# Attention maxima carried in a spare column of the token-major queries

**Profile.** How to read it: one execution, slowest core, us unless ns; L and a number is a source line. 1 busy time by engine, 2 the same in 40 slices (tenths; PEclk the granted TensorE clock), 3 DMA queues, 4 the chain that set the end, 5 groups by cost and what they waited for, 6 DMA issues and landing times.

```text
span 579.6 us, 10979 instructions
## 1 busy us (share of the span) xinstructions
PE 477.7 (82%) x3850; PEld 385.9 (67%) x3850; DVE 424.9 (73%) x1150; ACT 298.9 (52%) x693; POOL 144.6 (25%) x135
## 2 busy tenths in 40 slices
PE   1699989899598886695996996899678988999687
PEld 1377767667476765474774775777577777887676
DVE  7486765666965888878778778787488898884644
ACT  1566866767642223654654664675445726538230
POOL 5100100000620031233033033010262633634500
PEclk9889999999787978597897897899888999999898
DMA  6400000000000000000000000000000000000000
GB/s 197 165 2 20 1 17 4 2 18 0 1 1 2 1 14 6 0 2 19 1 2 19 3 0 0 0 1 1 2 1 0 1 2 18 2 2 17 1 17 21
DMA packets 6090, 8.41 MB, mean 15 GB/s; under 512 B 2081, under 2 KB 3745, under 8 KB 5921
## 3 DMA queue, kind: packets, MB, share of 16 engines
q1 hardware_dynamic: 6048, 7.87, 4.1%
HBM read 6.82 MB, written 1.05 MB: 14 GB/s over the span
## 4 chain that ended last, share of the span: by engine, by line
PE 42%; DVE 31%; issue 15%; ACT 6%; POOL 4%; DVEq 0%; POOLq 0%; ACTq 0%
PE bank L699 5%; PE bank L671 4%; PE bank L710 4%; PE bank L867 4%; PE bank L686 3%; DVE negm L1260 3%; DVE XH L1143 3%; PE bank L696 3%; PE bank L719 2%; DVE TH L1556 2%; DVE QK L1154 2%; PE bank L811 2%; PE bank L813 2%; PE bank L812 2%; DVE wide L1440 2%
## 5 line engine op out<-in xcount | busy, mean ns | idle before, releaser
L1260 DVE TENSOR_REDUCE negm<-bank 128x4 bf16<-128x512 f32 x128 | 87.3, 687 | 26.9 <-PE bank L686 25.6
L970 ACT ACTIVATE P<-bank 128x512 f32<-128x512 f32 x128 | 76.6, 598 | 57.9 <-PE bank L699 54.9
L699 PE MATMUL bank<-QT,KD 128*128 128x128 f32 x512 | 85.8, 292 | 0.0
L686 PE MATMUL bank<-KD,QT 128*128 128x512 f32 x128 | 68.1, 538 | 18.4 <-DVE QT L1170 11.1
L699 PEld LDWEIGHTS bank<-QT,KD 128*128 128x128 f32 x512 | 71.0, 201 | 0.0
L710 PE MATMUL bank<-P,V 128*32 128x128 f32 x1024 | 56.1, 292 | 0.4
L696 PE MATMUL bank<-MT,sel 128*128 128x128 bf16 x512 | 52.5, 227 | 0.0
L671 PE MATMUL bank<-ident,QK 128*128 128x128 f32 x256 | 43.6, 327 | 10.3 <-issue 5.0
L811 PE MATMUL bank<-wqkv_hi,QK 128*128 128x384 f32 x128 | 48.8, 381 | 3.5 <-DVE wide L1438 3.1
L671 PEld LDWEIGHTS bank<-ident,QK 128*128 128x128 f32 x256 | 37.2, 172 | 13.9 <-DVE QK L1154 7.2
L812 PE MATMUL bank<-wqkv_lo,QK 128*128 128x384 f32 x128 | 45.5, 355 | 0.0
(11 more groups left out here) (196 smaller groups left out, 1034.4 us busy)
## 6 DMA issues: line engine op xcount, KB each, us to landing
CT<-ctx_dram SPq DMA_DIRECT2D x8, 256.0 KB, 3.1
wide<-wqkv_dram SPq DMA_DIRECT2D x1, 1536.0 KB, 6.6
X<-x_dram SPq DMA_DIRECT2D x4, 256.0 KB, 5.3
out_dram<-X SPq DMA_DIRECT2D x4, 256.0 KB, 2.0
wmo<-wmo_dram SPq DMA_DIRECT2D x1, 512.0 KB, 7.0
wkv<-wkv_dram SPq DMA_DIRECT2D x2, 128.0 KB, 3.2
w_int<-wg_dram SPq DMA_DIRECT2D x1, 192.0 KB, 5.4
w_int<-wu_dram SPq DMA_DIRECT2D x1, 192.0 KB, 5.1
```

Source lines behind the costliest of these rows:

```text
L686: nc.tensor.matmul(bank[S_BANK[n % 2]][:], QT[:, s, t, :], KD[:, s, t].rearrange("p j k -> p (j k)"), start=True, stop=True).then_inc(L.s_ ...
L699: i = nc.tensor.matmul(dst[:, j * S:(j + 1) * S], KD[:, s, t, j, :], QT[:, s, t, :], start=False, stop=True, skip_group_check=True)
L970: nc.scalar.activation(P[:, n % PRING, :], bank[ST_BANK[n % 2]][:], ACT.Exp, scale=SCORE_SCALE)\
L1260: V_.tensor_reduce(negm[:, s, 4 * t:4 * t + 4], bank[S_BANK[n % 2]][:].rearrange("p (j k) -> p j k", j=4), AX, ALU.max, negate=True).then_ ...
```

**Old kernel.**

| what | value |
|---|---|
| median of 3 runs | 583.28 us (580.65 to 585.38) |
| profiled execution, its own time | 581.42 us |
| its span | 579.6 us |
| first cross attention, 60 to 140 us: busy PE / DVE / ACT | 73.5 / 52.9 / 55.7 of 80 us, granted clock 1.00 |
| second cross attention, 260 to 380 us: busy PE / DVE / ACT | 100.4 / 96.8 / 68.8 of 120 us, granted clock 0.87 |

**Task.**

```python
def _L0_xattn_ref(query, key, value, Wq, Wk, Wv, Wo):
    N_HEAD = 16                       # D = 8
    q = (query @ Wq.T).reshape(B, T, H, D).transpose(0, 2, 1, 3)
    k = (key @ Wk.T).reshape(B, T, H, D).transpose(0, 2, 1, 3)
    v = (value @ Wv.T).reshape(B, T, H, D).transpose(0, 2, 1, 3)
    att = jnp.einsum('bhqd,bhkd->bhqk', q, k) * scale
    att = jax.nn.softmax(att, axis=-1)
    y = jnp.einsum('bhqk,bhkd->bhqd', att, v)
    return y.transpose(0, 2, 1, 3).reshape(B, T, C) @ Wo.T
...
x = x + _L0_xattn_ref(_layernorm(x, axis=-1), ctx_1024, ctx_1024, ...)
```

**Change tried.** The selector matrix, its construction, the bf16 matmuls and the DVE transposes go. DVE writes the maxima into one column (part 3, column 0 of 8) of each head's query block in QK4, where the keys hold a 1. Once the four maxima reductions of a sequence are done, PE turns the query blocks of the sequence again (4 transposes into SIDE bank 6) and ACT copies them over QT, so that the key-major product has the maxima in it. Part 3 was the fourth of the pairs (low query by low key), which is no longer computed; the low parts are written once and not twice. For the next group POOL clears the column. The second turn takes a SIDE bank for a while, so the first layer's projections and turns stand at other units and wait for its copy (`qm_moved`).

```diff
-                 "turn": (7, 10, 14, 17), "move1": (7, 11, 14, 17), "move2": (8, 12, 15, 18)},
+        WHEN = ({"stats": 0, "var": 0, "xh": 1, "xt": 3, "project": (3, 5, 7, 12), "lo": (3, 5, 8, 13),
+                 "turn": (8, 10, 14, 17), "move1": (8, 11, 14, 17), "move2": (9, 11, 15, 18)},
...
             for n in range(UNITS if has_next else UNITS + TILES + LAG):
-                if (n + 2) % TILES == 0 and of(n + 2):
-                    group, unit = of(n + 2)
-                    step_mt(group, unit // TILES)
                 step_scores(of(n + AHEAD), of(n))
...
                     (step_o, step_on, step_out, step_add)[phase](group, unit // TILES)
+                if (n + 2) % TILES == 0 and of(n + 2):
+                    group, unit = of(n + 2)
+                    step_qm(group, unit // TILES)
                 for step, *which in side.get(n, ()):
...
+            def clear_max(L, g, s):
+                pool.wait_ge(L.qm_ps, GROUP * (g - 1) + s + 1)
+                nc.gpsimd.tensor_tensor(QK4[:, s, 0, :, MAX_ROW, 0].bitcast(F32R), mhalf[:, 0:H], mhalf[:, 0:H], ALU.subtract).then_inc(L.q_clear, 1)
...
                     def turn(s):
+                        if s == 1:
+                            qm_moved(GROUP * g)
+                        if s == (2 if layer == 0 else 3):
+                            qm_moved(GROUP * g + 1)
...
                         if t == 0:
-                            pe.wait_ge(L.mt_sb, GROUP * g + s + 1)
-                        for j in range(4):
-                            nc.tensor.matmul(dst[:, j * S:(j + 1) * S], sel[:, 4 * t + j, :], MT[:, s, :],
-                                             start=(j == 0), stop=False, skip_group_check=True)
+                            pe.wait_ge(L.qm_sb, GROUP * g + s + 1)
                         for j in range(4):
                             i = nc.tensor.matmul(dst[:, j * S:(j + 1) * S], KD[:, s, t, j, :], QT[:, s, t, :],
-                                                 start=False, stop=True, skip_group_check=True)
+                                                 start=True, stop=True)
...
+                def step_qm(g, s):                                   # PE
+                    pe.wait_ge(L.max_done, UNITS * g + TILES * (s + 1))
+                    ...
+                    for t in range(TILES):
+                        i = nc.tensor.transpose(bank[SIDE[0]][:, t * S:(t + 1) * S], heads_block(s, 0, t), ident[:])
+                    i.then_inc(L.qm_ps, 1)
...
+                def step_qm(g, s):                                   # ACT
+                    act.wait_ge(L.qm_ps, GROUP * g + s + 1)
+                    nc.scalar.copy(QT[:, s].rearrange("p t q -> p (t q)"), bank[SIDE[0]][:]).then_inc(L.qm_sb, 1)
...
             def split_lo(s, src):
                 for w in range(2):
-                    i = V_.tensor_tensor(parts(s, w, 1), twice(src[w]), QK4[:, s, w, :, 0:1, :].broadcast_to([128, H, 2, D]),
-                                         ALU.subtract)
+                    i = V_.tensor_tensor(lo_part(s, w), src[w].rearrange("p (h d) -> p h d", d=D), QK4[:, s, w, :, 0, :], ALU.subtract)
...
-                        V_.tensor_reduce(negm[:, s, 4 * t:4 * t + 4], bank[S_BANK[n % 2]][:].rearrange("p (j k) -> p j k", j=4),
+                        V_.tensor_reduce(QK4[:, s, 0, 4 * t:4 * t + 4, MAX_ROW, 0].bitcast(F32R), bank[S_BANK[n % 2]][:].rearrange("p (j k) -> p j k", j=4),
                                          AX, ALU.max, negate=True).then_inc(L.max_done, 1)
-                def step_mt(g, s):                                   # DVE
-                    dve.wait_ge(L.max_done, UNITS * g + TILES * (s + 1))
-                    wait(dve, L.st_ps, UNITS * g + TILES * (s - GROUP + 1))
-                    for i in range(4):
-                        r = slice(32 * i, 32 * i + 32)
-                        last = V_.transpose(MT[r, s, r], negm[r, s, :])
-                    last.then_inc(L.mt_sb, 1)
...
-            V_.tensor_copy(sel[:], rows_of[:].unsqueeze(2).broadcast_to([128, H, 128])).then_inc(selectors, 1)
```

More of the change, by code:

```diff
@@ L73, in build @@
         ident = sb("ident", [128, 128])
-        rows_of = sb("rows_of", [128, H])
-        sel = sb("sel", [128, H, 128], BF16)
         causal = sb("causal", [128, 128])
@@ L118, in build @@
         V = sb("V", [128, GROUP, H, 32])
-        negm = sb("negm", [128, GROUP, 32], BF16)
-        MT = sb("MT", [128, GROUP, S], BF16)
         P = sb("P", [128, PRING, 4 * S])
@@ L181, in build @@
         const_in = sem("const_in")
-        selectors = sem("selectors")
         w0_in, wf_in, w1_in, wm_in = (sem(n) for n in ("w0_in", "wf_in", "w1_in", "wm_in"))
@@ L219, in __init__ @@
                 self.max_done = sem(f"{layer}_max_done")
-                self.mt_sb = sem(f"{layer}_mt_sb")
+                self.qm_ps = sem(f"{layer}_qm_ps")
+                self.qm_sb = sem(f"{layer}_qm_sb")
+                self.q_clear = sem(f"{layer}_q_clear")
                 self.st_ps = sem(f"{layer}_st_ps")
@@ L312, in _ @@
             load_x(0)
-            for dst, n in ((ident, "ident"), (rows_of, "rows_of")):
-                sp.dma_start(dst[:], a[n]).then_inc(const_in, 16)
+            sp.dma_start(ident[:], a["ident"]).then_inc(const_in, 16)
             for dst, n in ((wq[0], "wq0"), (wkv[0], "wkv0"), (wo[0], "wo0")):
@@ L343, in _, with hi_parts, lo_part, heads_block @@
             sp.wait_ge(stored, 16 * GROUPS)
-        def parts(s, w, lo):
-            v = QK4[:, s, w].rearrange("p h (a b) d -> p h a b d", a=2)
-            return (v[:, :, lo, :, :] if w == 0 else v[:, :, :, lo, :]).bitcast(F32R)
+        MAX_ROW = 3
+        def hi_parts(s, w):
+            return QK4[:, s, w, :, 0:2 + w:1 + w, :].bitcast(F32R)
+        def lo_part(s, w):
+            return QK4[:, s, w, :, 2 - w, :].bitcast(F32R)
+        def heads_block(s, w, t):
+            return QK4[:, s, w, 4 * t:4 * t + 4].rearrange("p h a d -> p (h a d)")
         def k_block(s, j):
@@ L361, in wait, with skip, core @@
                 engine.wait_ge(semaphore, value)
-        def core(g, step_scores, step_mt, step_pv, step_o, step_on, step_out, step_add, side):
+        def skip(*_):
+            pass
+        def core(g, step_scores, step_pv, step_o, step_on, step_out, step_add, step_qm, side):
             has_prev = not isinstance(g, int) or g > 0
@@ L390, in core @@
                     (step_o, step_on, step_out, step_add)[phase](group, unit // TILES)
+                if (n + 2) % TILES == 0 and of(n + 2):
+                    group, unit = of(n + 2)
+                    step_qm(group, unit // TILES)
                 for step, *which in side.get(n, ()):
                     step(*which)
-        WHEN = ({"stats": 0, "var": 0, "xh": 1, "xt": 3, "project": (3, 4, 5, 6), "lo": (3, 4, 5, 7),
-                 "turn": (7, 10, 14, 17), "move1": (7, 11, 14, 17), "move2": (8, 12, 15, 18)},
+        WHEN = ({"stats": 0, "var": 0, "xh": 1, "xt": 3, "project": (3, 5, 7, 12), "lo": (3, 5, 8, 13),
+                 "turn": (8, 10, 14, 17), "move1": (8, 11, 14, 17), "move2": (9, 11, 15, 18)},
                 {"stats": 0, "var": 0, "xh": 1, "xt": 2, "project": (3, 4, 4, 5), "sum": (3, 4, 4, 5), "newton": 6,
@@ L414, in side_steps, with first_steps @@
             return side
-        def first_steps(layer, prepare, done=(), step_scores=None, step_mt=None):
+        def first_steps(layer, prepare, done=(), step_scores=skip, step_qm=skip):
             side = side_steps(layer, -1, lambda g: {n: f for n, f in prepare(g).items() if n not in done})
@@ L421, in first_steps @@
                 ahead = n + AHEAD - UNITS
-                if ahead >= 0 and step_scores:
-                    if (n + 2) % TILES == 0 and n + 2 >= UNITS:
-                        step_mt(0, 0)
+                if ahead >= 0:
                     step_scores((0, ahead), None)
+                if n + 2 == UNITS:
+                    step_qm(0, 0)
                 for step, *which in side.get(n, ()):
@@ L453, in build @@
         ROUTE_SHIFT = 0
-        def skip(*_):
-            pass
         def of_group(t, g):
@@ L520, in _ @@
             nc.gpsimd.memset(mhalf[:], -0.5).then_inc(fills, 1)
-            nc.gpsimd.memset(negm[:], 0.0).then_inc(F.x_done, 1)
-            nc.gpsimd.memset(MT[:], 0.0).then_inc(fills, 1)
+            for w in range(2):
+                nc.gpsimd.memset(QK4[:, :, w, :, MAX_ROW, :], 0.0).then_inc(fills, 1)
             nc.gpsimd.memset(ones[:], 1.0).then_inc(fills, 1)
-            nc.gpsimd.memset(rw2[:], 0.0).then_inc(fills, 1)
+            pool.wait_ge(fills, 4)
+            nc.gpsimd.memset(QK4[:, :, 1, :, MAX_ROW, 0:1], 1.0).then_inc(fills, 1)
             nc.gpsimd.memset(V[:], 0.0).then_inc(fills, 1)
-            pool.wait_ge(fills, 5)
+            pool.wait_ge(fills, 6)
             nc.gpsimd.memset(V[:, :, :, D:D + 1], 1.0).then_inc(fills, 1)
@@ L532, in token_rstd @@
```

(95 more changed lines are left out.)

**Effect.** Slower: a run takes 6.1% more time than it did.

The changed kernel took 620.63 us (median of four, 614.28 to 624.71) beside 583.09 us for the kernel before: a ratio of 1.0608, 95% interval 1.051 to 1.0706. The profiled execution took 619.45 us, with a span of 617.7 us.

What follows compares the result with a forecast made beforehand. PE was taken to pace the first attention, PE and DVE the second. PE's minus 4, DVE's minus 6, the start's minus 1 and plus 4 to 7 of waits gave about minus 6: likeliest 576 us, range 565 to 590.

Steps and rivals of the forecast that it cites:

- the way to the slower side that was named: Both attentions: chained bank hand-overs add 38 us against 23 and 6 removed, ending at 592 us; slower by over 1%: 0.20.
- the hand-overs of bank 6: Units 10 and 14 (first attention), 10 (second): PE waits for the new copy; 7 us lost, 4 to 7 really delaying.
- 0.6 us on PE for each second turn: PE, both attentions: four added transposes a sequence take 0.6 us, 19 us over 32 sequences.
- nine waits of 0.8 us of PE for the new copy: Before the next group's turn in the same unit, PE waits some 0.8 us for ACT's copy, nine times, 7 us.
- The added and removed work: PE: 23 us of bf16 matmuls removed, 19 us of transposes added, about 4 us of queue time gained.
- 0.18 for PE: PE, each unit: four bf16 matmuls removed save 0.18 us, 23 us over 128 units.
- 1 us was to be saved at the start: Start of the kernel: the selector build goes, saving about 1 us.
- The written sum: Whole kernel: minus 4, minus 6, minus 1, plus 4 to 7 gives about minus 6 us; likeliest time 576 us.
- The relief of DVE: DVE loses 35 us over both layers; a third of the second attention's 17 us counts as path time, 6 us.
- ACT's 19 us: ACT, both attentions: a copy of 586 ns a sequence, 19 us in all, on an engine with slack.

**Why the prediction missed.**

The forecast was 576 us, a little faster; the kernel took 620.6 us, 6.1% slower, beyond even the way to the slower side that was named (592 us). The main cause: the second turn of the queries shares bank 6 with the preparation of the next group, and every engine runs in a fixed order, so that each hand-over of the bank holds what stands behind it. With the second turn, its copy and their waits taken out and the new order left in, the kernel took 567.6 to 584.0 us in ten executions, about the time of the kernel before. In the profiles the three groups that prepare a next one went from 125.5 to 110.2 us in the first attention and from 145.1 to 125.1 in the second (before: 107.6 and 131.1).

- **The step that failed: the hand-overs of bank 6 were put at 4 to 7 us.** The forecast had 0.6 us on PE for each second turn and nine waits of 0.8 us of PE for the new copy. In the six groups above that is 14 us for 24 turns and 4 to 7 us of waits, some 20 us; taking the second turn out was worth 35 us there. The single wait was sized rightly, 0.87 us. What was missing is the other direction: the second turn must itself wait for the bank to be emptied. In the second attention PE waited 1.36 us for DVE's move, ACT 2.68 us for PE, and ACT's key moves and next exponential stood behind, 6.15 us from one exponential to the next where there had been 2.85. DVE's and ACT's moves placed one unit earlier took this to 2.4 us, and the three groups from 145.1 to 136.1 us in the one trace there is; its clock was also higher, 0.900 for 0.854 over the span, so not all of this need be the hand-over's. The Trainium skill, in "TensorE: Matmul & The Clock Gate", Part 1 (queue depths), calls ACT and DVE strict first-in-first-out; the trace agrees: the key moves, ready since 362.5, began at 367.03, behind the copy that began at 366.55.
- **The new order had no term in the sum.** To make room for the second turn, the next group's first turn went from unit 7 to 8 in the first attention, while the scores that need it stayed at unit 10. ACT has to fit four key moves of 0.58 us, an exponential and a copy into that, and PE's wait for it grew from 0.27 to 2.73 us. The new order put alone into the old kernel cost 21 us (ratio 1.036); the turn put back to unit 7 in the changed kernel brought the ratio from 1.061 to 1.0435, and the three groups of the first attention from 125.5 to 112.9 us. But with the order left in and the second turn taken out, the same waits of 2.6 to 2.8 us were there and the groups took 110.2 us. In these runs the order cost much only where PE also had the bf16 matmuls or the second turn to do; why is open.
- **The clock was held constant.** Before, the first attention ran at a granted clock of 1.00 from 60 to 140 us; after, at 0.88. Behind the 2.73 us wait, PE ran for 9 us at 1.2 GHz, four matmuls taking 0.95 us for 0.56. With twenty useless matmuls in that wait the clock of the stretch was 1.00 again and the groups took 115.4 us, in the one trace there is, for 125.5 (121.9 in another trace of the same first attention); the run's whole time (ratio 1.0585, interval 1.0534 to 1.0636) does not settle its worth. The clock alone does not explain the loss: without the second turn, seven executions at 0.862 to 0.879, no higher than the changed kernel's 0.854 to 0.880, took no more than 584.0 us. The Trainium skill, in "TensorE: Matmul & The Clock Gate", Part 1, says that "the default state is throttled, and activity releases the throttle"; the trace agrees as to direction. The same page of the Trainium skill, Part 4, has it that transposes do not count as activity as matmuls do, which would make a change from bf16 matmuls to transposes bad for the clock by itself. No run here isolates that; with the new order alone, and all bf16 matmuls kept, the clock was 0.86. In the second attention the clock fell as well, from 0.87 to 0.81 between 300 and 380 us, and how much of its loss is the clock's was not separated.
- **The added and removed work was about right where it can be seen alone.** In the last group of the second attention, where no next group is being prepared and the clock is at its upper level in all traces, 15 units took 26.1 us before, 24.1 after, and 23.2 without the second turn. So the removals gave 2.9 us, 0.19 us a unit, where the forecast had 0.18 for PE and some more for DVE, and three second turns with their copies took 0.9 us, less than the 0.6 us each of the forecast. The copy took 586 ns. One small term went the other way: 1 us was to be saved at the start, and the first exponential came 2.6 us later, for a reason that stays open. The written sum, about minus 6, gives 577 us and not 576, which changes nothing.
- **The relief of DVE, 6 us in the forecast, cannot be told apart.** DVE lost 33 us of work and its idle time before the reduction of the maxima rose from 26.9 to 78.8 us. Without the second turn the three groups of the second attention took 6.0 us less than before, but PE's own relief is in that too. ACT's 19 us do not show as a load: with the copy on DVE the kernel took 623.1 us, no less, though the copy's new place cost something itself (the last group of the second attention took 26.4 us for 24.1).

What is left open: a change of unit 10 of both attentions, where the second turn and the next turn follow each other, and the 2.6 us at the start were not tried. At the start of the second attention the trace shows a further wait: the low parts were ready at 251.6 us, and PE turned them at 254.97, released by POOL's new clear, which stands behind POOL's work on the keys.

```profile
251.12 0.49 DVE L1215 TENSOR_TENSOR QK<-wide,QK 128x128 fp32r<-128x128 f32 x2 [0.78 <-ACT QK L973]
...
254.61 0.21 POOL L587 MEMSET QK<- 128x64 f32 x1
...
254.97 1.94 PE L715 MATMUL bank<-ident,QK 128*128 128x128 f32 x8 [7.95 <-POOL QK L587]
```

That is 3.4 us, and the stretch between the attentions grew by 5.2. But in the traces of all changed kernels, which have this clear, the stretch was between 1.2 us shorter and 5.5 us longer than before, so what the wait is worth is not shown; its removal was not tried either.

**What to carry to other kernels.**

Before pricing a change by the work that it adds and removes, list the buffers that it borrows: for each, who must have emptied it, in which place of that engine's order this stands, and what stands behind in the same order. A step moved by one slot to make room is a cost of its own: follow it to its consumer, count the work that must fit between, and try it alone, both in the old kernel and in the new one, as the two answers can differ: here 21 us and 10. Where an engine has both a wait and a clock that follows its activity, a wait of some 2.7 us can cost more than itself; look at the granted clock of the stretch before calling it full.

**What the runs showed of the hardware.**

A wait of 2.3 to 2.8 us on an otherwise dense PE, in the three groups of the first attention, was followed by a stretch at 1.2 GHz in 13 of 15 cases (five traces); in two, of 2.59 and 2.60 us, the clock stayed at 2.4 GHz for more than 35 us. Twenty fp32 matmuls of 128x128 put into the wait (2.45 us) kept the 80 us at a granted clock of 1.00, where the same code without them had 0.88 and 0.95 in two traces. And fewer PE instructions did not mean less busy PE: 384 matmuls fewer, 481.1 us busy for 477.7.
